# A three-pass graph kernel: the output rows of the third pass, made inside the pass or behind it

## The diff under test

The list of units that are finished inside the third pass becomes empty; that of the second pass stays. All 14 units of the third pass are thus made by the loop behind it, which handled three. Its products use four PSUM banks, so that the unit four places on waits for the sums of the earlier one to be read; the h2 rows of a unit are loaded behind the store of the unit three places ahead of it, from the same buffer.

```diff
@@ -518,11 +518,11 @@
-        EARLY = (None, early_units(1), early_units(2))
+        EARLY = (None, early_units(1), [])
         NE = (0, len(EARLY[1]), len(EARLY[2]))
         TAIL = [None] + [[v for v in range(NV) if v not in [e.v for e in EARLY[layer]]] for layer in (1, 2)]
         ORDER = [None] + [[e.v for e in EARLY[layer]] + TAIL[layer] for layer in (1, 2)]
-        assert len(TAIL[1]) <= 4 and len(TAIL[2]) <= 3
+        assert len(TAIL[1]) <= 4
@@ -785,10 +785,11 @@
-            for i in range(NE[2] + 2, NV):
-                load_h2(i)
+            load_h2(NE[2] + 2)
             for i in range(NE[2], NV):
                 store_out(i)
+                if i + 3 < NV:
+                    load_h2(i + 3)
@@ -1445,7 +1446,9 @@
                 if layer == 2:
                     for i in range(NE[2], NV):
-                        unit_products(2, i, post_ps[i - NE[2]]).then_inc(products_done, 1)
+                        if i - NE[2] >= 4:
+                            pe.wait_ge(z2_made, NE[2] + i - 3)
+                        unit_products(2, i, post_ps[(i - NE[2]) % 4]).then_inc(products_done, 1)
                     continue
@@ -2351,7 +2354,7 @@
                         for j, t in enumerate(tiles_of(ORDER[2][i])):
-                            last = add_sum(z_e[i % 3][:, j, :], post_ps[i - NE[2]][:, j, :], t)
+                            last = add_sum(z_e[i % 3][:, j, :], post_ps[(i - NE[2]) % 4][:, j, :], t)
                         last.then_inc(z2_made, 1)
```

## The program it belongs to

```python
h = jnp.maximum(_layernorm(x, axis=-1), 0.0)
x = x + _L0_gnn_ref(h, edge_index, W1, b1, W2, b2)      # passes 1 and 2
h = jnp.maximum(_layernorm(x, axis=-1), 0.0)
# pass 3, with x = h:
et = edge_emb_W[edge_type]
m = jax.nn.relu(jnp.concatenate([x[src], et], axis=-1) @ msg_W.T + msg_b)
agg = jax.ops.segment_sum(m, dst, num_segments=x.shape[0])
agg = agg / jnp.clip(deg, 1.0)[:, None]
out = agg @ upd_W.T + upd_b
h = x + out
mu = jnp.mean(h, axis=-1, keepdims=True)
var = jnp.mean((h - mu) ** 2, axis=-1, keepdims=True)
return (h - mu) * jax.lax.rsqrt(var + LN_EPS) * ln_g + ln_b   # added to x by the caller
```

## Baseline

| | |
|---|---|
| time, median of three runs | 2532.66 us (2495.61 to 2552.4) |
| the profiled execution's own time | 2505.27 us |
| its span in the profile | 2503.5 us |
| busy in the span: TensorE / VectorE / ScalarE / GpSimd | 75% / 55% / 40% / 50% |
| mean granted TensorE clock | 0.891 |
| last addition of sums into `agg` | at 2478.83 us |

### Profiler output for the unedited kernel

How to read it: one execution, slowest core, us unless ns; L and a number is a source line. 1 busy time by engine, 2 the same in 40 slices (tenths; PEclk the granted TensorE clock), 3 DMA queues, 4 the chain that set the end, 5 groups by cost and what they waited for, 6 DMA issues and landing times.

```text
span 2503.5 us, 42814 instructions
## 1 busy us (share of the span) xinstructions
PE 1881.9 (75%) x15953; PEld 1478.3 (59%) x15953; DVE 1372.8 (55%) x3823; ACT 997.6 (40%) x1990; POOL 1242.4 (50%) x1310
## 2 busy tenths in 40 slices
PE   0378777778787867777777776767888888888886
PEld 0256555556566655555555555556776767677675
DVE  7656555655556643344445443445655656656655
ACT  5345444445444445455555554541112122212212
POOL 3455454554455455444444544415654655555553
PEclk9998887888898989889888988968998999999998
DMA  4222232222222235223333333343443444445442
GB/s 135 85 81 77 76 95 73 86 79 74 75 82 76 78 120 145 82 85 105 94 87 102 107 89 92 96 139 122 152 129 115 144 133 132 136 126 154 125 133 64
DMA packets 164881, 261.54 MB, mean 104 GB/s; under 512 B 30792, under 2 KB 133402, under 8 KB 164666
## 3 DMA queue, kind: packets, MB, share of 16 engines
q1 hardware_dynamic: 116026, 159.03, 20.6%
q0 software_dynamic: 48640, 99.69, 14.7%
HBM read 235.47 MB, written 23.13 MB: 103 GB/s over the span
## 4 chain that ended last, share of the span: by engine, by line
PE 41%; issue 10%; another core or an unknown queue 6%; ACT 3%; DVE 3%; POOL 1%; DMA 0%; DVEq 0%; POOLq 0%; ACTq 0%; SPq 0%
PE banks L1180 40%; ACT region_a L1143 2%; DVE region_a L2163 1%; POOL rows L857 1%; DVE rows L2189 0%; PE banks L1268 0%; DVE hot L1790 0%; ACT rows L1155 0%; DVE src_hot L2150 0%; DVE region_b L2018 0%; DMA region_b<-in_etype 0%; ACT region_a L1150 0%; ACT region_b L975 0%; DVE x_or_cnt L1797 0%
## 5 line engine op out<-in xcount | busy, mean ns | idle before, releaser
L857 POOL DMA_INDIRECT rows<-table,src_all x1152 | 1172.8, 1018 | 1120.2 <-PE banks L1180 761.4
L1180 PE MATMUL banks<-region_a 128*128 128x256 bf16 (+2 forms) x6324 | 1161.1, 308 | 99.6 <-issue 90.1
L1143 ACT ACTIVATE region_a<-banks 128x384 bf16<-128x384 f32 x1508 | 686.7, 498 | 771.1 <-PE banks L1180 453.6
L1180 PE MATMUL banks<-htab,src_hot 128*128 128x128 bf16 (+2 forms) x3536 | 699.7, 282 | 326.5 <-issue 159.9
L1180 PEld LDWEIGHTS banks<-region_a 128*128 128x128 bf16 (+2 forms) x6324 | 744.4, 124 | 337.5 <-issue 172.7
L1180 PEld LDWEIGHTS banks<-htab,src_hot 128*128 128x128 bf16 x3536 | 303.3, 101 | 446.8 <-issue 231.7
L2150 DVE TENSOR_SCALAR src_hot<-src_in,part_no 128x896 bf16<-128x896 bf16 (+1 forms) x336 | 149.8, 447 | 423.9 <-PE banks L1180 304.5
L1180 PE MATMUL banks<-hot,rows 128*128 128x128 bf16 (+1 forms) x3040 | 287.8, 253 | 62.6 <-issue 51.1
L1180 PEld LDWEIGHTS banks<-hot,rows 128*128 128x128 bf16 (+1 forms) x3040 | 266.8, 135 | 84.9 <-issue 80.4
L1150 ACT ACTIVATE region_a<-banks 128x896 f32<-128x896 f32 (+1 forms) x104 | 89.7, 862 | 373.1 <-remote 236.3
L2163 DVE TENSOR_SCALAR region_a<-columns,slot_dst 128x256 f32<-128x256 f32 x676 | 200.5, 365 | 3.8 <-remote 3.8
(11 more groups left out here) (216 smaller groups left out, 1160.7 us busy)
## 6 DMA issues: line engine op xcount, KB each, us to landing
src_in<-src_tab SPq DMA_DIRECT2D x168, 224.0 KB
src_in<-src_tab SPq DMA_DIRECT2D x168, 192.0 KB
region_b<-in_etype SPq DMA_DIRECT2D x52, 512.0 KB
rows<-table,src_all POOLq DMA_INDIRECT x1152
region_b<-type_tab SPq DMA_DIRECT2D x52, 224.0 KB
region_b<-type_tab SPq DMA_DIRECT2D x52, 192.0 KB
table<-htab SPq DMA_DIRECT2D x14, 384.0 KB, 2.6
table<-htab SPq DMA_DIRECT2D x14, 288.0 KB, 3.1
```

The source lines that it names most:

```text
L857: nc.gpsimd.indirect_dma_start(out=to[:, c, :], out_offset=None, in_=tab[layer], in_offset=bass.IndirectOffsetOnAxis(ap=cols[:, c:c + 1], ...
L1143: nc.scalar.activation(picked[u % 2][:, j, :], pick_ps[t % 4], ACT.Copy)\
L1180: return nc.tensor.matmul(to, left, right, start=start, stop=stop)
```

## A guess before measuring

The loop through three row buffers was to bound the stage behind the pass: 11.3 us a unit, 124 us for eleven, less 13 us about 110, taken as 104. Expected 2637 us, between 2595 and 2670.

## Measured

Run time went up by 4.3%.

| | before | after |
|---|---|---|
| time, median of ten runs | 2520.88 us (2470.66 to 2552.4) | 2602.49 us (2581.57 to 2633.72) |
| the profiled execution's own time | 2505.27 us | 2602.55 us |
| its span | 2503.5 us | 2600.4 us |
| last addition of sums into `agg` begins | 2478.83 us | 2471.04 us |
| from there to the end of the span | 24.7 us | 129.4 us |

The changed kernel is slower: ratio 1.0434 to the kernel before, 95% interval 1.0368 to 1.05, and each of its runs is longer than any of the kernel before.

What follows compares the result with a forecast made beforehand.

Steps and rivals of the forecast that it cites:

- The main cause: Behind the third pass: three row buffers make scaling, addition, store, load and next step one loop, about 11.3 us a unit.
- 3.6 us of VectorE: Behind the pass: one VectorE step of a unit, 2483.93 to 2487.50 us, its 0.55 us addition standing for the scaling.
- 1.0 to 1.3 us of GpSimd: Behind the pass: GpSimd's addition for a unit, after the scaling and before the store, 1.0 to 1.3 us.
- 4.0 us for the store: Behind the pass: a unit's store, 4.0 us, from issue at 2474.70 to the waiting load's issue near 2478.7.
- 2.6 us for the load: Behind the pass: loading a unit's h2 rows, about 2.6 us, estimated from the table stores' issue to landing.
- some 6 us off: Behind the pass: transfers may be somewhat shorter with the queue idle, so about 110 us was taken as 104.
- 13 us of TensorE work: In the third pass: TensorE sets the pace; removing 78 product records, 12.7 us, shortens the pass by about 13 us.
- The way to the other side: Some 60 us off the pass, hidden round trip, 40 us behind: about 2513 us; chances: over 2% faster 0.02, within 2% 0.04.

## Review

### Why the forecast had the right direction, and a loop that was too long

**The main cause, that a buffer's round trip paces the stage behind the pass, holds.** The forecast said that with all 14 output units behind the pass, three row buffers would string scaling, addition, store, load and the next unit's sums into one loop without overlap. That is what the runs show. The stage behind the pass grew from 24.7 to 129.4 us, 104.7 us for eleven units, while the whole kernel went from a span of 2503.5 to 2600.4 us and the time ended at 1.0434 of before. VectorE waits 65.8 us of the stage for loads. With one buffer more the stage shrank to 81.1 us, and with a buffer for every unit to 62.6 us with no wait for a load at all, though every unit was still stored and loaded. What remained above before, 37.9 us, is VectorE's own 3.4 us a unit. So of the 104.7 us about 67 are the round trips of the buffers and 38 are VectorE's work, which had stood inside the pass.

**The step that was mis-sized is the store.** The forecast added 3.6 us of VectorE, 1.0 to 1.3 us of GpSimd, 4.0 us for the store and 2.6 us for the load to 11.3 us a unit, 124 us in all; the stage grew by 9.5 us a unit. In the trace after the change a turn takes, from the start of the sums to the end of the scaling, 3.08 us for a unit of three tiles (2488.44 to 2491.52); from there 1.10 us to the issue of the store, 2.09 us to the issue of the load, and 2.66 us until the rows are used at 2497.37. All but the store agree with the forecast within about half a microsecond. The stores of the stage landed in 2.1 us for 192 KB and 2.3 us for 256 KB (DMA issues of 2480 to 2600 us: count, KB each, median us to landing):

```profile
out_dram<-region_b SPq DMA_DIRECT2D x7, 256.0 KB, 2.3
out_dram<-region_b SPq DMA_DIRECT2D x7, 192.0 KB, 2.1
```

The 4.0 us came from one store of the kernel before, issued at 2474.70 us while the pass still ran. A load that must wait for it was issued 4.1 us later, and the forecast took the time between as the store's. The trace bears that reading out. The load's issue, and SyncE's wait just ahead of it (2478 to 2479 us):

```profile
2478.78 0.33 SPq L662 DMA_DIRECT2D region_b<-h_tab  x1
```

```profile
SPq L662 <- DMA out_dram<-region_b: 0.5, 1, 0.5
```

SyncE's last 0.5 us were a wait that this store ended. But the store was an odd one: of its sixteen completions in the trace fifteen had come by 2477.12 us, 2.4 us after the issue, and the last came at 2478.76. Two loads were in flight beside it, and one packet of an instruction queue, from 2475.60 to 2477.19 us (2474 to 2482 us: packets, MB, share of 16 DMA engines):

```profile
q8 instruction: 1, 0.02, 1.2%
```

That this packet held the last completion back would fit, but isn't shown. So the store's time was read rightly, and what failed was to take one store beside other transfers as the price in a stage where the DMA engines are 16% busy. The forecast allowed for shorter transfers there, but took only some 6 us off for it, where 1.8 us a unit, some 20 us, was due.

The Trainium skill ("DMA: Bandwidth & Descriptors", section "Latency and other measured facts") says that a DMA has a fixed cost of about 2 us, most of it the round trip that confirms the write in memory, and less under a light load. The stores here, 2.1 and 2.3 us with the DMA engines 16% busy, are of that size; that the cost falls with the load no run here shows.

**What the pass gained was taken as 13 us of TensorE work, and that isn't settled.** The forecast credited only TensorE's 12.7 us of products to the pass, and not the work of the other engines. In the changed kernel's trace the pass was 4.1 us shorter. Four traces of the pass without the units (the changed kernel, the two with more buffers, and the one with the units left out) average 781.1 us against 794.2 in the one trace of the kernel before, 13 us less, but lie between 772.0 and 790.1, and with the products made twice the pass was 9.6 us longer. That looks like the forecast, but it proves nothing, as it goes with when the pass began: the three earliest starts have the three longest passes, and the latest start the shortest. Counted from the start of the span nothing was gained: the last addition into `agg` began at 2478.8 and 2473.5 us in the two traces with the units inside the pass, and at 2477.4 on average, 2471.0 to 2484.6, in the four without them. What the traces do show is that VectorE's part was not paid in full: its busy time in the pass fell by 38 us in the changed kernel, from 479.48 to 441.49, and the pass was at most 22 us shorter in any of the four. These are the windows of the pass, before and after:

```profile
1684.66:2478.83 794.17, 658.98 (x5382) 566.16 (x5382) 479.48 (x1274) 161.42 (x206) 429.68 (x427) 0.94 0.43 131
```

```profile
1680.92:2471.04 790.12, 661.38 (x5304) 568.83 (x5304) 441.49 (x1107) 143.53 (x156) 415.71 (x416) 0.92 0.41 126
```

**The way to the other side did not open.** The forecast's strongest case for a faster kernel needed 60 us off the pass and a hidden round trip. With the eleven units left out of the kernel altogether the time was 1.0007 of before (0.993 to 1.0085), which leaves no room for 60 us. With the round trip taken away by a buffer for each unit, the kernel was still slower than before, 1.0238 (1.015 to 1.0326): the work of the eleven units costs 38 us behind the pass, and inside it some 18 us at most by that interval, perhaps nothing.

**The sum.** 2637 us was forecast, 2595 to 2670, and 2602.49 us measured: 34.5 us less, and 7 us above the lower end of the range. The loop was priced at 124 us and the stage grew by 104.7, 19 us less; some 6 of these the forecast had already taken off. It also counted from 2532.66 us, the median of three runs, while ten runs put the kernel before at 2520.88, 12 us lower. These two make some 25 us. What is left, and the 13 us for the pass, can't be read apart from the runs' own spread: the kernel before alone lay between 2470.66 and 2552.4 us.

### What to carry to other kernels

Work moved out of a stage that hides it is priced by the longest loop that its buffers allow, not by its busy time: here 3.4 us of VectorE a unit became 9.5 us, because three buffers let a unit's store and the load into the same buffer run alone. Before a pipeline of that depth is made longer, write down one buffer's round trip and divide it by the steps that can run meanwhile: with three buffers it held one VectorE step and a unit took 9.5 us, with four it held two and a unit took 5.1. That one buffer took 48 of 105 us back. And take a latency from several transfers, in a stretch as busy as the one that is forecast: one store beside other transfers gave 4.1 us, fourteen in the quiet stage 2.1 and 2.3.

### What was not expected of the hardware

The first two passes do the same work in all six traces (the two kernels and the four variants), yet the third load of source rows for the third pass was issued anywhere from 1669.7 us (products made twice) to 1707.4 us (eleven units left out), 38 us apart. That is more than the 13 us that the pass was to gain. But the last addition into `agg` begins within 13.6 us in all six, from 2471.0 to 2484.6 us: a pass that began late was shorter, and why is open. So the length of the pass in one trace says little about what was taken out of it.

With a buffer for each unit eleven loads were issued in a row, and those of 192 KB took 4.7 us to land (median), against about 2.5 us from issue to use for one alone. The stage didn't notice, as VectorE was still busy with the first three units.

The granted TensorE clock was 0.54 in the stage behind the pass, mostly the lower of its two levels (1.2 of 2.4 GHz), where TensorE was busy 19.4 of 129 us; in the stretch inside the pass it was 0.93. A product record took 364 ns there against 281 ns in the pass before; as TensorE was waiting for VectorE, this cost no time.
